# Attention passes of a graph network: two engines' loops written out, block numbers packed four to a word

### What does this kernel compute?

```python
def gat_conv(x, src, dst, W, att_src, att_dst, bias, n_nodes):
    h = (x @ W).reshape(n_nodes, 4, 64)
    alpha = leaky_relu((h * att_src).sum(-1)[src] + (h * att_dst).sum(-1)[dst])
    m = segment_max(alpha, dst)
    e = exp(alpha - m[dst])
    w = e / clip(segment_sum(e, dst), 1e-16)[dst]
    return segment_sum(w[:, :, None] * h[src], dst).reshape(n_nodes, 256) + bias
```

### What does the change do?

In the attention passes the loops of VectorE and TensorE over the batches become straight-line code with constant addresses and wait values. `lay_out_walk` also packs the block numbers, four fields of 6 bits to a word and four words a batch; VectorE loads those words in all five passes and takes each number out by a shift and a mask. TensorE loads the 15 single numbers as before, from a constant address. In the plain sums the loops stay. Two small tiles of the attention passes now share the room of others.

```diff
+FIELD_BITS = 6
+FIELD = 1 << FIELD_BITS
+PER_WORD = 4
+WORDS = -(-K // PER_WORD)
+def walk_blocks(nc, g, q):
+    _, words = nc.values_load_multi_w_load_instructions(
+        g.blocks_of[0:1, bass.ds(q * WORDS, WORDS)], engines=[ENG.DVE], min_val=0,
+        max_val=FIELD ** PER_WORD - 1, skip_runtime_bounds_check_because=SKIP)
+    return [nc.s_assert_within((words[k // PER_WORD] >> (FIELD_BITS * (k % PER_WORD))) & (FIELD - 1),
+                               0, BLOCKS - 1, skip_runtime_bounds_check_because=SKIP)
+            for k in range(K)]
...
 # lay_out_walk, VectorE: packing, once
-                w.step(dve, dve.tensor_copy(g.block_of[0:1, :], p_brow[0:1, 0:STEPP]))
+                row = p_brow[0:1, 0:STEPP].rearrange("a (q k) -> a q k", k=K)
+                whole = K // PER_WORD
+                w.step(dve, dve.tensor_copy(words[:, :, 0:whole], row[:, :, PER_WORD - 1::PER_WORD]))
+                w.inc(dve.scalar_tensor_tensor(
+                    out=words[:, :, 0:whole], in0=words[:, :, 0:whole], scalar=float(FIELD),
+                    in1=row[:, :, PER_WORD - 2:whole * PER_WORD:PER_WORD], op0=ALU.mult,
+                    op1=ALU.add))
+                w.step(dve, dve.tensor_copy(words[:, :, whole], row[:, :, K - 1]))
+                for n in (1, 0):
+                    w.step(dve, dve.scalar_tensor_tensor(
+                        out=words[:, :, :], in0=words[:, :, :], scalar=float(FIELD),
+                        in1=row[:, :, n::PER_WORD], op0=ALU.mult, op1=ALU.add))
+                w.inc(dve.tensor_copy(g.block_of[0:1, :], p_brow[0:1, 0:STEPP]))
+                w.step(dve, dve.tensor_copy(g.blocks_of[0:1, :],
+                                            words[:, :, :].rearrange("a q n -> a (q n)")))
...
 # aggregate_attention
-        diag = sb.sb(f"{tag}_diag", [KH, 2, KH], FP32)
+        diag = fwd[:, 0:2 * KH].rearrange("p (a e) -> p a e", a=2)
-        t2 = sb.sb(f"{tag}_t2", [P, K, HEADS], FP32)
+        t2 = flat(last_max[:, :, :])[:, 0:KH].rearrange("p (k h) -> p k h", h=HEADS)
...
 # TensorE, node_scores
-                    blk = blocks_of(q, ENG.PE)
+                    _, blk = nc.values_load_multi_w_load_instructions(
+                        g.block_of[0:1, q * K:(q + 1) * K], engines=[ENG.PE], min_val=0,
+                        max_val=BLOCKS - 1, skip_runtime_bounds_check_because=SKIP)
...
 # the loop over the batches, once on TensorE (pe) and once on VectorE (dve)
-                with pe.Fori(0, LOOPS) as i:
-                    for b in range(SLOTS):
-                        turn(i * SLOTS + b, i, b)
-                for b in range(PEELED):
-                    turn(LOOPS * SLOTS + b, LOOPS, b, last=b == PEELED - 1)
+                for q in range(BATCHES):
+                    turn(q, q // SLOTS, q % SLOTS, last=q == BATCHES - 1)
...
 # VectorE, turn
-                    blk = blocks_of(q, ENG.DVE)
+                    blk = walk_blocks(nc, g, q)
...
 # aggregate, VectorE, turn (its loop stays)
-                    _, blk = nc.values_load_multi_w_load_instructions(
-                        g.block_of[0:1, bass.ds(q * K, K)], engines=[ENG.DVE], min_val=0,
-                        max_val=BLOCKS - 1, skip_runtime_bounds_check_because=SKIP)
+                    blk = walk_blocks(nc, g, q)
```

More of the change, by code:

```diff
@@ L135, in lay_out_walk @@
         dlb = sb.sb("w_dlb", [P, CHUNKS, P], BF16)
+        words = sb.sb("w_words", [1, BATCHES, WORDS], FP32)
         small = sb.sb("w_small", [P, 3, CHUNKS], FP32)
@@ L681, in after @@
             return i * SLOTS + b, i, b
-        def blocks_of(q, engine):
-            _, vals = nc.values_load_multi_w_load_instructions(
-                g.block_of[0:1, bass.ds(q * K, K)], engines=[engine], min_val=0,
-                max_val=BLOCKS - 1, skip_runtime_bounds_check_because=SKIP)
-            return vals
         def slot(b):
@@ L865, in head @@
                     if k == 0 and first:
-                        if not isinstance(n, int):
+                        if n:
                             dve.wait_ge(t01_kept, n * 16)
@@ L1665, in __init__ @@
         self.block_of = sb.sb("block_of", [1, STEPP], I32)
+        self.blocks_of = sb.sb("blocks_of", [1, BATCHES * WORDS], I32)
         self.iota_f = sb.sb("iota_f", [P, P], FP32)
```

### What does the profiler show before the change?

The page is one execution under the profiler, slowest core; times in us unless marked ns, Lnnn a source line. Parts: engine busy times, 40 slices in busy tenths (PEclk is TensorE's granted clock), DMA queues, the critical chain, the costliest instruction groups (busy, mean ns, idle before and its releaser), DMA issues. The chain is left out here.

```text
span 7567.1 us, 108191 instructions
## 1 busy us (share of the span) xinstructions
PE 4676.3 (62%) x17068; PEld 3360.1 (44%) x17069; DVE 4400.4 (58%) x15255; ACT 3077.4 (41%) x11915; POOL 4211.6 (56%) x4426
## 2 busy tenths in 40 slices
PE   4566666604444457677777557777769997444443
PEld 2344444403333346344444334444438886333332
DVE  2577777774444447677777657777772111545546
ACT  1566666600000004577777447777763332000000
POOL 0566666517777740667777247677740002777774
PEclk9777777757677778677777667777779998676776
DMA  4545554423333321444444344444444444333333
GB/s 110 149 139 143 145 142 141 126 89 105 105 105 105 104 76 65 128 126 128 129 128 130 104 128 127 126 131 127 127 116 160 164 169 143 105 104 105 105 104 94
DMA packets 446604, 918.31 MB, mean 121 GB/s; under 512 B 83769, under 2 KB 270406, under 8 KB 446182
## 3 DMA queue, kind: packets, MB, share of 16 engines
q0 software_dynamic: 211632, 594.38, 28.6%
q1 hardware_dynamic: 234565, 320.40, 12.9%
HBM read 721.94 MB, written 168.54 MB: 118 GB/s over the span
## 5 line engine op out<-in xcount | busy, mean ns | idle before, releaser
L714 POOL DMA_INDIRECT sb_a_rows<-gat_rows,sb_src_rows x2637 | 2524.4, 957 | 1757.5 <-issue 1237.3
L818 ACT ACTIVATE sb_a_rows<-sb_a_rows,sb_a_ex 128x65 f32<-128x65 f32 x10548 | 2546.4, 335 | 5.7
L785 PE MATMUL ps_a_psum<-sb_a_rows,sb_a_onehot 128*128 128x268 f32 x5274 | 2071.3, 540 | 454.2 <-DVE sb_a_onehot L830 281.4
L1069 PE MATMUL ps_a_psum<-sb_a_rows,sb_a_onehot 128*128 128x256 f32 x3516 | 1076.8, 476 | 1304.4 <-DMA sb_a_rows<-node_rows,sb_src_rows 724.4
L785 PEld LDWEIGHTS ps_a_psum<-sb_a_rows,sb_a_onehot 128*128 128x128 f32 x5274 | 1247.5, 259 | 1027.3 <-DVE sb_a_onehot L830 618.8
L1069 PEld LDWEIGHTS ps_a_psum<-sb_a_rows,sb_a_onehot 128*128 128x128 f32 x3516 | 829.1, 245 | 1552.5 <-issue 1323.2
L1056 POOL DMA_INDIRECT sb_a_rows<-relation_rows,sb_rel_rows x879 | 836.2, 951 | 1034.6 <-ACTq L1046 766.9
L1100 DVE TENSOR_TENSOR sb_sums<-sb_sums,ps_a_psum 128x256 f32 x1758 | 736.3, 419 | 767.0 <-PE ps_a_psum L1069 747.1
L830 DVE TENSOR_SCALAR sb_a_onehot<-sb_iota_f,sb_place 128x128 f32<-128x128 f32 x2637 | 766.8, 291 | 690.7 <-issue 611.4
L849 DVE TENSOR_TENSOR sb_sums<-sb_sums,ps_a_psum 128x268 f32 x2460 | 1060.5, 431 | 64.4 <-PE ps_a_psum L785 27.6
L1056 POOL DMA_INDIRECT sb_a_rows<-node_rows,sb_src_rows x879 | 834.5, 949 | 455.5 <-issue 267.6
(11 more groups left out here) (193 smaller groups left out, 3413.8 us busy)
## 6 DMA issues: line engine op xcount, KB each, us to landing
relation_rows<-sb_rel_out SPq DMA_DIRECT2D x98, 1024.0 KB, 4.4
sb_a_turned<-edge_to_node SPq DMA_DIRECT2D x118, 480.0 KB
sb_a_rows<-gat_rows,sb_src_rows POOLq DMA_INDIRECT x2637
sb_a_places<-places_in_block SPq DMA_DIRECT2D x59, 480.0 KB
edge_to_node<-sb_a_turned SPq DMA_DIRECT2D x59, 480.0 KB
gat_rows<-sb_p_rows SPq DMA_DIRECT2D x21, 938.0 KB, 4.4
sb_f_own_rows<-gat_rows SPq DMA_DIRECT2D x21, 938.0 KB
sb_a_rows<-node_rows,sb_src_rows POOLq DMA_INDIRECT x879
```

What stands on the lines that cost most here:

```text
L714: pool.indirect_dma_start(out=G[:, q % SLOTS, k, :], out_offset=None, in_=g.table, in_offset=bass.IndirectOffsetOnAxis(ap=g.rows[:, q * K ...
L785: nc.tensor.matmul(p_sum[:, k % OHS, 0:ROW], onehot[:, k % OHS, :], G[:, b, k, :], start=True, stop=True).then_inc(summed, 1)
L818: last = act.activation(part, part, ACT.Copy, scale=ex[:, b, k * HEADS + h:k * HEADS + h + 1])
L1069: nc.tensor.matmul(p_sum[:, k % OHS, 0:DIM], onehot[:, k % OHS, :], G[:, b, k, :], start=True, stop=True).then_inc(summed, 1)
```

### How long did it take before?

| what | value |
|---|---|
| time, median of 3 runs | 7558.13 us (7557.36 to 7563.72) |
| the profiled execution: time, span | 7568.9 us, 7567.1 us |
| TensorE busy (matmul) | 4676.3 us, 62% |
| VectorE busy | 4400.4 us, 58% |
| ScalarE busy | 3077.4 us, 41% |
| GpSimd busy | 4211.6 us, 56% |
| instruction queues | 3.13 MB and 0.39 MB |

### What happened to the run time?

Change in run time: -4.2%.

The kernel after takes **7243.46 us** (median of 4 runs, 7242.86 to 7244.8) beside 7557.74 us before: a ratio of 0.9583, 95% interval 0.9567 to 0.96, or 314 us less. The profiled execution has a span of 7243.0 us.

The account below looks back on a forecast made before the run. The prediction took VectorE's pause at attention batch starts to set the pace, with GpSimd's gathers capping the saving at 332 us. 177 x 1.45 = 257 us, so 7558 - 257 = 7301 us; predicted 7300 us, range 7228 to 7420.

Parts of the forecast that it names:

- the shorter load: VectorE, attention batch start: 15 block-number loads cost 2.9 us each batch in plain sums; four loads an estimated 0.8 us.
- VectorE's pause at each batch's start sets the pace: Attention passes: VectorE sets the pace of 177 batches; its unexplained idle time at batch starts is 611.4 us, 3.45 us each.
- The pause is the load of 15 numbers, so four words shorten it: VectorE, attention batch start: idle time falls from 3.45 to 0.8 to 2.4 us, saving 1.0 to 2.7 us a batch.
- Taking the numbers out of the words costs 1.6 us if it all stands in front, and little if it hides: VectorE, attention batches: some 30 register operations at 53 ns, 1.6 us in front or little behind vector work.
- TensorE's own 15 loads may take back some tenths of a microsecond: TensorE, attention batches: still loads 15 numbers singly, closer behind VectorE's restart; may take back some tenths of a microsecond.
- GpSimd's 18.8 us a batch of gathers caps the gain at 332 us; 1.45 us a batch arrive: Attention passes: gathers each 1.25 us; GpSimd's 332.5 us slot wait limits savings to 332 us; 1.45 us a batch expected.
- Written-out code must be fetched anew, which could cost 3 us a batch: Attention passes, VectorE and TensorE: fetching could hold VectorE 3 us, net +1.55 us a batch, about 7832 us; slower: chance 0.09.
- The plain sum passes gain nothing: Plain sum passes: they already wait for the gathers and gain nothing; packing the words adds a few microseconds once.

### Why the time fell as forecast, though one reason was wrong

The main cause: **VectorE's loop over the batches is gone.** 51 of its turns cost 158.1 us, and its computed addresses and wait values about 126 us more. The forecast was 7300 us, the measurement 7243.46 us. The sum held and its attribution did not, so the closeness is in part luck: what the forecast built on, the shorter load, brought 28.6 us by itself and 44 us once the loops were written out. TensorE's clock is no rival: with only VectorE's loop body made longer the mean granted clock was 0.746 beside 0.749 before, and the 158.1 us still went.

- *VectorE's pause at each batch's start sets the pace.* Right. Put down to "issue" it was 611.4 us, in 158 of the 177 batches; 77.8 us more, in the other 19, are put down to TensorE, so the mean was 3.9 us and not 3.45 us. It fell to nothing with the change (1.5 us); the batch on VectorE went from 21.6 to 19.0 us in the first attention pass and from 20.4 to 18.8 us in the third.
- *The pause is the load of 15 numbers, so four words shorten it.* This is the step that failed. It took the mean pause for one thing. In the trace the pause was 3.0 to 3.7 us inside a loop body and 6.2 to 7.1 us where the loop had turned back, each some 2 us shorter in every fourth batch, where the same load took 1.5 us instead of 3.4 us. With packed words and the loops kept the kernel took 7536.23 us, a mere 28.6 us less. With the loops written out and the 15 single loads kept it took 7294.88 us, 269.9 us less. With VectorE's loop body stretched from 3 batches to 27 and nothing else changed, 158.1 us went: 51 turns fewer, 3.1 us each. With packed words and TensorE's loop kept, going from a body of 27 batches (7394.1 us) to no loop on VectorE (7262.62 us) was worth a further 136 us against the kernels run beside them, some 10 of them for the last three turns and the rest for constant addresses and wait values. TensorE's loop was worth 12 to 19 us.
- *Taking the numbers out of the words costs 1.6 us if it all stands in front, and little if it hides.* Neither. The shifts and masks stand ahead of each add, and the short steps at a batch's end then follow one another more slowly: adds 0.58 us apart became 0.73 to 0.74 us apart with packed words in the loop, and 0.64 became 0.80 us apart with the loops written out. In the loop that took back part or all of what the shorter pause saved. In the first attention pass the part of a batch with the pause took 2.3 us less (6.30 to 4.00 us) and the rest 1.5 us more; in the third it was 1.6 us less (6.05 to 4.47 us) and 2.0 us more.
- *TensorE's own 15 loads may take back some tenths of a microsecond.* Right in kind, and larger in size: TensorE still needs a median of 3.57 us for them; it began some 4 us ahead of VectorE's restart before, and some 1.3 us ahead after. VectorE's wait for the node scores rose from 46.4 to 185.5 us, 0.8 us a batch. TensorE's load takes 1.6 us in every fourth batch, 45 in all; in 44 of these VectorE does not wait, and in the other 133 batches it does. So a short load in every batch is the next thing to try; no run did.
- *GpSimd's 18.8 us a batch of gathers caps the gain at 332 us; 1.45 us a batch arrive.* The term was sized too small: 314.3 / 177 = 1.78 us arrived, and GpSimd's wait for slots fell from 332.5 to 9.5 us, with 1.25 us from one gather to the next before and after. The cap was near, but was not the only one: with a fifth of the gathers left out the time fell by just 48 us more, to 7195.57 us.
- *Written-out code must be fetched anew, which could cost 3 us a batch.* The opposite held: straight-line code paid nothing that the trace shows (1.5 us idle ahead of 2637 one-hot matrices, with 4.35 MB through the instruction queues instead of 3.52), and what cost 3 us was the turn of the loop.
- *The plain sum passes gain nothing.* Right to 2.5 and 3.5 us; they wait for gathers, though their pause, too, shrank from 172.2 to 72.0 us in the first of them.

Open: which part of the constants brings the 126 us (addresses, wait values, or fewer queue entries), what VectorE waits for after its branch, and why written-out steps with single numbers are 0.64 us apart where the loop's are 0.58 us. None was tried alone.

### What carries over to other kernels?

When an engine's pause recurs, list it batch by batch before explaining its mean: a longer one at the first batch of every loop body points to the loop's turn, and a longer body tests it with one edit. Do the same with the load behind a pause: here its median hid that every fourth one took less than half as long. Count register work per step, not only at the batch's start; a saving in loads that is paid for with shifts ahead of every short instruction can be lost again nearly whole. Before trusting a cap from one engine's issue rate, take some of that engine's work away and see what is left.

### What did the hardware show that was not expected?

- A turn of VectorE's loop over three attention batches (457 rows of the trace) cost 3.1 us (158.1 us for 51 turns), while its branch and register rows add up to 0.19 us: after a branch back, no row follows for a median of 3.15 us. In the plain sums' loop of 281 rows it is 0.2 us.
- Loading 15 words from SBUF into VectorE's registers took 3.39 us, 0.23 us each, in three batches of four, and 1.54 us, 0.10 us each, in the fourth; TensorE took 3.57 and 1.58 us. Four words took 0.34 us, 0.09 us each. The short loads are those that begin at a multiple of 16 bytes from the row's start; that this is the reason was not tried. The Trainium skill (Runtime: NRT & Kernel Launch, Instruction fetch mechanics) gives about 0.2 us a register, for loads from HBM; these loads come from SBUF, and only the longer of them are near it.
- A one-hot matrix (0.28 us) and an add (0.43 us) follow one another each 0.58 us in the loop and each 0.73 us once up to two more ALU_OP rows of 45 ns stand ahead of the add; written out, the same rows take the pair from 0.64 to 0.80 us. So 90 ns of queue rows cost 0.15 to 0.16 us a step. That the written-out pair is slower than the loop's, though it lost its register work for the waits, is not explained.
